# Edge counts of a four-layer GNN kernel by two digits of 80, with the table laid out by nodes through memory

### What does this kernel compute?

```python
edge_index = jnp.stack([src, dst])          # 100000 integers each, 0 <= n < 6250, dst sorted
# layer 0: softmax over the edges of one source, sum over the edges of one target
amax = jax.ops.segment_max(alpha, row, num_segments=n)
asum = jax.ops.segment_sum(jnp.exp(alpha - amax[row]), row, num_segments=n)
out  = jax.ops.segment_sum(msg, col, num_segments=n)
deg  = jax.ops.segment_sum(jnp.ones((row.shape[0],), xl.dtype), col, num_segments=n)
# layers 1 to 3: segment_sum / segment_max over dst in the same way
```

### What was edited?

Both digits now have base 80 (80 x 80 = 6,400 slots). The two digits lie side by side, and one VectorE operation makes both one-hots of a batch, 2 x 80 x 16 elements, where two operations made 128 x 16 and 50 x 16. The matmul's stationary operand is 80 columns wide instead of 128 and its moving operand 80 instead of 50. The table [80, 80] is copied from PSUM, stored to memory as 6,400 words in node order, and loaded back as [128, 50]; the stage ends only when both loads have landed.

```diff
+SIDE = 80
-        self.hi, self.lo = s.sb(name + "hib", [P, NC], BF16), s.sb(name + "lob", [P, NC], BF16)
-        self.oh, self.ol = s.sb(name + "oh", [P, RING2, P, TALLY], BF16), s.sb(name + "ol", [P, RING2, NB, TALLY], BF16)
-        self.table = s.ps(name + "tally", [P, NB])
+        self.pair, self.hot = s.sb(name + "pair", [P, 2, NC], BF16), s.sb(name + "hot", [P, RING2, 2, SIDE, TALLY], BF16)
+        self.table, self.sums = s.ps(name + "tally", [SIDE, SIDE]), s.sb(name + "sums", [SIDE, SIDE])
...
     def offer(self, eng, t):
         for c in self.share(t):
             if c >= RING2:
                 eng.wait_ge(self.tallied, c - RING2 + 1)
-            cols = slice(c * TALLY, (c + 1) * TALLY)
-            v.tensor_tensor(self.oh[:, c % RING2], self.g.steps[:], bc_mid(self.hi[:, cols], P), ALU.is_equal)
-            v.tensor_tensor(self.ol[:, c % RING2], self.g.steps[:, 0:NB], bc_mid(self.lo[:, cols], NB), ALU.is_equal).then_inc(self.offered, 1)
+            shape = [P, 2, SIDE, TALLY]
+            self.nc.vector.tensor_tensor(self.hot[:, c % RING2], self.g.steps[:].unsqueeze(1).to_broadcast(shape),
+                                         self.pair[:, :, c * TALLY:(c + 1) * TALLY].unsqueeze(2).to_broadcast(shape), ALU.is_equal).then_inc(self.offered, 1)
...
             for u in range(TALLY):
-                mm = self.nc.tensor.matmul(self.table[:], self.oh[:, c % RING2, :, u], self.ol[:, c % RING2, :, u], start=False, stop=False)
+                mm = t_.matmul(self.table[:], self.hot[:, c % RING2, 0, :, u], self.hot[:, c % RING2, 1, :, u], start=False, stop=False)
             mm.then_inc(self.tallied, 1)
...
-                for tally, count in zip(tallies, (count_src, count_dst)):
-                    tally.take(eng, count).then_inc(counted, 1)
-                eng.wait_ge(counted, 2)
+                for tally in tallies:
+                    tally.take(eng).then_inc(counted, 1)
                 eng.wait_ge(fetched, 16)
...
                 sp.dma_start(back[:], g.sorted_a.rearrange("(p j) -> p j", j=NC)).then_inc(fetched, 16)
+                for k, tally in enumerate(tallies):
+                    sp.wait_ge(counted, k + 1)
+                    sp.dma_start(g.counts[k].rearrange("(p j) -> p j", j=SIDE), tally.sums[:]).then_inc(summed[k], 16)
+                for k, count in enumerate((count_src, count_dst)):
+                    sp.wait_ge(summed[k], 16)
+                    sp.dma_start(count, by_nodes(g.counts[k].rearrange("(n o) -> n o", o=1))[:, :, 0]).then_inc(laid, 16)
+                sp.wait_ge(laid, 16 * 2)
...
-                g.zero, g.steps = q.sb("zero", [P, U * QROW]), q.sb("steps", [P, P, TALLY], BF16)
+                g.zero, g.steps = q.sb("zero", [P, U * QROW]), q.sb("steps", [P, SIDE, TALLY], BF16)
```

More of the change, by code:

```diff
@@ L321, in digits @@
         chain(v.tensor_copy(key, self.raw))
[L322 to L325, removed]
+        rounded(v, chain, hi, key, 1.0 / SIDE, -(SIDE - 1) / 2.0 / SIDE)
+        chain(v.scalar_tensor_tensor(lo, hi, -float(SIDE), key, ALU.mult, ALU.add))
+        v.tensor_copy(self.pair[:, 0], hi)
+        chain(v.tensor_copy(self.pair[:, 1], lo))
     def share(self, t):
@@ L330, in offer @@
     def offer(self, eng, t):
-        v = self.nc.vector
         for c in self.share(t):
@@ L334, in offer @@
                 eng.wait_ge(self.tallied, c - RING2 + 1)
-            cols = slice(c * TALLY, (c + 1) * TALLY)
-            v.tensor_tensor(self.oh[:, c % RING2], self.g.steps[:], bc_mid(self.hi[:, cols], P), ALU.is_equal)
-            v.tensor_tensor(self.ol[:, c % RING2], self.g.steps[:, 0:NB], bc_mid(self.lo[:, cols], NB), ALU.is_equal).then_inc(self.offered, 1)
+            shape = [P, 2, SIDE, TALLY]
+            self.nc.vector.tensor_tensor(self.hot[:, c % RING2], self.g.steps[:].unsqueeze(1).to_broadcast(shape),
+                                         self.pair[:, :, c * TALLY:(c + 1) * TALLY].unsqueeze(2).to_broadcast(shape), ALU.is_equal).then_inc(self.offered, 1)
     def count(self, pe, t):
+        t_, zero = self.nc.tensor, self.g.zmat[:, 0:SIDE]
         if t == 0:
-            self.nc.tensor.matmul(self.table[:], self.g.zmat[:], self.g.zmat[:, 0:NB], start=True, stop=False)
+            t_.matmul(self.table[:], zero, zero, start=True, stop=False)
         for c in self.share(t):
@@ L344, in count, with take @@
             for u in range(TALLY):
-                mm = self.nc.tensor.matmul(self.table[:], self.oh[:, c % RING2, :, u], self.ol[:, c % RING2, :, u], start=False, stop=False)
+                mm = t_.matmul(self.table[:], self.hot[:, c % RING2, 0, :, u], self.hot[:, c % RING2, 1, :, u], start=False, stop=False)
             mm.then_inc(self.tallied, 1)
         if t == self.turns - 1:
-            self.nc.tensor.matmul(self.table[:], self.g.zmat[:], self.g.zmat[:, 0:NB], start=False, stop=True).then_inc(self.counted, 1)
-    def take(self, eng, count):
+            t_.matmul(self.table[:], zero, zero, start=False, stop=True).then_inc(self.counted, 1)
+    def take(self, eng):
         eng.wait_ge(self.counted, 1)
-        return self.nc.vector.tensor_copy(count, self.table[:])
+        return self.nc.vector.tensor_copy(self.sums[:], self.table[:])
 def pack(v, chain, key, top, low, tmp, sign):
@@ L371, in sort_by_source @@
         ipart, irow = s.sb("ipart", [P, 1], I32), s.sb("irow", [P, P], I32)
-        isteps = s.sb("isteps", [P, P, TALLY], I32)
+        isteps = s.sb("isteps", [P, SIDE, TALLY], I32)
         tmp = s.sb("tmp", [P, WIDE], I32)
@@ L382, in sort_by_source @@
         cleared, zeroed, counted = s.sem("cleared"), s.sem("zeroed"), s.sem("counted")
+        summed, laid = [s.sem(f"summed{k}") for k in range(2)], s.sem("laid")
         fkey = s.sb("fkey", [P, NC])
@@ L400, in _ @@
                 pool.wait_ge(cleared, 1)
-                nc.gpsimd.iota(isteps[:], pattern=[[1, P], [0, TALLY]], base=0, channel_multiplier=0).then_inc(io, 1)
+                nc.gpsimd.iota(isteps[:], pattern=[[1, SIDE], [0, TALLY]], base=0, channel_multiplier=0).then_inc(io, 1)
             @block.vector
@@ L2527, in kernel_body @@
         g.scores0, g.stats = dram("scores0", (NP, 4)), dram("stats", (EP + 1 + P, 8))
-        g.scores_i = dram("scores_i", (NP, 4))
+        g.scores_i, g.counts = dram("scores_i", (NP, 4)), [dram(f"counts{k}", (NP,)) for k in range(2)]
         g.table0, g.table1 = dram("table0", (NP, ROW0)), dram("table1", (NP, D))
```

### What does the profiler show before the change?

How to read it: one execution, slowest core, us unless ns; L and a number is a source line. 1 busy time by engine, 2 the same in 40 slices (tenths; PEclk the granted TensorE clock), 3 DMA queues, 4 the chain that set the end, 5 groups by cost and what they waited for, 6 DMA issues and landing times. The chain is left out here.

```text
span 7044.3 us, 27591 instructions
## 1 busy us (share of the span) xinstructions
PE 1022.3 (15%) x4502; PEld 687.4 (10%) x4502; DVE 4009.2 (57%) x8039; ACT 762.6 (11%) x1695; POOL 4868.6 (69%) x4956
## 2 busy tenths in 40 slices
PE   7520136000000000000067730000000010000000
PEld 5520125000000000000033310000000010000000
DVE  8999997444444443434346677776333463444446
ACT  1013333000000100000045420000000030000002
POOL 0037777677777677777767777777777777777775
PEclk9999669555555555555589975555555555555555
DMA  3054000244444343333349963324333322333332
GB/s 57 1 204 179 2 11 2 59 104 107 109 111 111 97 114 103 104 106 106 91 170 327 329 215 119 114 81 109 103 105 106 106 77 70 105 99 98 102 102 69
DMA packets 556794, 771.99 MB, mean 110 GB/s; under 512 B 122156, under 2 KB 433250, under 8 KB 537034
## 3 DMA queue, kind: packets, MB, share of 16 engines
q0 software_dynamic: 159120, 283.64, 17.2%
q1 hardware_dynamic: 379284, 375.57, 16.5%
q10 hardware_dynamic: 18210, 111.02, 4.1%
HBM read 357.68 MB, written 412.16 MB: 109 GB/s over the span
## 5 line engine op out<-in xcount | busy, mean ns | idle before, releaser
L776 POOL DMA_INDIRECT l3z_rows<-table,l3z_idx x784 | 804.0, 1025 | 249.4 <-issue 238.6
L2473 POOL DMA_INDIRECT l2s_krow<-table_k,l2s_idx x784 | 774.1, 987 | 260.3 <-issue 257.4
L927 POOL DMA_INDIRECT l2z_rows<-proj,l2z_idx x784 | 765.6, 977 | 250.5 <-issue 238.6
L927 POOL DMA_INDIRECT l0z_rows<-table,l0z_idx x784 | 742.6, 947 | 249.1 <-issue 238.6
L927 POOL DMA_INDIRECT l1z_rows<-table,l1z_idx x784 | 739.8, 944 | 248.5 <-issue 238.6
L1916 POOL DMA_INDIRECT first_sj<-scores,first_atdst x544 | 542.2, 997 | 182.1 <-issue 182.1
L2428 PE MATMUL l2s_bank<-l2o_wr,l2s_fed 128*128 128x512 f32 x800 | 381.4, 633 | 117.6 <-ACT l2s_fed L2452 101.0
L960 DVE TENSOR_TENSOR l1z_msg<-l1z_rows,l1z_factors 128x1024 f32<-128x1024 f32 (+1 forms) x50 | 60.0, 1200 | 553.9 <-DMA l1z_rows<-table,l1z_idx 553.9
L960 DVE TENSOR_TENSOR l2z_msg<-l2z_rows,l2z_factors 128x1024 f32<-128x1024 f32 (+1 forms) x50 | 60.0, 1200 | 512.6 <-DMA l2z_rows<-proj,l2z_idx 512.2
L2410 DVE SCALAR_TENSOR_TENSOR l2s_qrow<-l2s_qrow,g_dokeep,l2s_zrow 128x82 f32<-128x82 f32 x1568 | 345.5, 301 | 6.7 <-DMA l2s_qrow<-table_q,l2s_first 6.1
L823 DVE TENSOR_TENSOR l3z_e<-l3z_rows,l3h_sd 128x16 f32<-128x16 f32 (+1 forms) x50 | 9.1, 182 | 553.5 <-DMA l3z_rows<-table,l3z_idx 553.5
(11 more groups left out here) (581 smaller groups left out, 5085.9 us busy)
## 6 DMA issues: line engine op xcount, KB each, us to landing
proj<-l2s_proj ACTq DMA_DIRECT2D x100, 1024.0 KB
spread_q<-prep_zero SPq DMA_DIRECT2D x98, 656.0 KB
l2s_zrow<-spread_q SPq DMA_DIRECT2D x98, 656.0 KB, 4.2
prefix<-l0z_acc SPq DMA_DIRECT2D x196, 256.0 KB, 3.1
prefix<-l1z_acc SPq DMA_DIRECT2D x196, 256.0 KB
prefix<-l2z_acc SPq DMA_DIRECT2D x196, 256.0 KB
prefix<-l3z_acc SPq DMA_DIRECT2D x48, 1040.0 KB, 4.2
l0z_rows<-table,l0z_idx POOLq DMA_INDIRECT x784
```

The costliest lines, as they stand in the source:

```text
L776: nc.gpsimd.indirect_dma_start(out=rows[:, k % RING, u, :], out_offset=None, in_=table, in_offset=bass.IndirectOffsetOnAxis(ap=idx[:, lo + ...
L927: nc.gpsimd.indirect_dma_start(out=rows[:, k % RING, c * (hi - lo) + u, :], out_offset=None, in_=table, in_offset=bass.IndirectOffsetOnAxi ...
L2473: nc.gpsimd.indirect_dma_start(out=krow[:, h, u, :], out_offset=None, in_=g.table_k, in_offset=bass.IndirectOffsetOnAxis(ap=idx[:, h, u:u ...
```

### How long did it take before?

| | before |
|---|---|
| time, median of 3 runs | 7051.96 us |
| profiled execution, its own time | 7046.07 us |
| its span | 7044.3 us |
| VectorE busy in the span | 4009.2 us (57%) |
| GpSimd busy | 4868.6 us (69%) |
| TensorE busy, weight load busy | 1022.3 us, 687.4 us |
| stage with the counts | 114 us to 438 us of the span |
| VectorE busy from 175 to 215 us, in that stage | 38.53 of 40 us |
| TensorE weight load busy in the same 40 us | 22.06 us |
| granted TensorE clock there | 1.00 |

### Faster or slower?

The edit cost 0.62% of the run time.

The changed kernel takes 7093.05 us (median of 8 runs, 7091.54 to 7102.28) where the kernel before takes 7051.25 us (8 runs): a ratio of 1.0062, 95% interval 1.0051 to 1.0073. It was forecast at 7030 us; it is some 42 us slower. The profiled execution has a span of 7088.9 us, against 7044.3 us.

The account below looks back on a forecast made before the run. The prediction took VectorE to bound the counts' stage, TensorE close behind. From 7052 us it took off 23 for the stage and added 1.5 for the detour through memory: about 7030 us, range 7018 to 7046.

Parts of the forecast that it names:

- What bounds the stage: Stage with the counts: VectorE bounds it, with TensorE close behind; VectorE already waits 0.38 us on the two-deep ring.
- VectorE's work: Counts' compares: one of 2560 elements takes 1.49 us, costs 1.40 instead of 1.62 us a batch; 21.6 us less over 98.
- TensorE's pace: Counts' matmuls: from about 102 ns each to about 85 ns, so that about 23 us of gain arrive.
- its other two branches: Counts' matmuls: pace following the sum of columns, about 92 ns, some 16 us arrive; pace staying at 102 ns, some 6.
- The detour through memory: End of the counts' stage: an added store and load of the tables cost 1 to 2 us.
- What the stage loses, the kernel loses: Second sort and gathers start behind the stage's barrier, so what the stage saves, the kernel saves.
- The way to the other side: Counts' compare: four-dimensional broadcast halves its rate, 2.8 us a batch, about 115 us more, 7167 us; any slower result 0.08.

### Why was the prediction wrong?

The change made the kernel 42 us slower (7093.05 against 7051.25 us), and the forecast was 23 us less in the stage and 1.5 us more for the new detour. Main cause: TensorE reads both operands of the counts' matmul with a step of 16 elements from column to column. At that step a moving column costs 1.9 to 2.0 ns, and a stationary column 1.9 ns when 80 or 96 are loaded, but not when all 128 are. The change took the moving operand from 50 to 80 columns and the stationary one from 128 to 80, and each of these two alone is enough to raise the pace from 102 to 153 ns a matmul. VectorE, which fills a ring of two buffers, then waited 77.5 us for TensorE instead of 9.4 us.

- *What bounds the stage.* "VectorE bounds it, with TensorE close behind" held for the kernel before. The change turned it round.
- *VectorE's work: one compare of 1.49 us, started every 1.40 us, 21.6 us less in 98 batches.* Right. The compare took 1.49 us. With both operands read as neighbouring elements, and VectorE's work as in the change, the waits were 4.5 us and the stage ended 28.3 us earlier than before, 75.9 us earlier than with the change; the kernel took 7018.56 us, ratio 0.9954 (0.9937 to 0.9971). The gain that was forecast, and some us more, is there for a TensorE that keeps up.
- *TensorE's pace: about 85 ns, at worst 102.* This is the step that failed. The forecast let the pace follow the stationary width or the sum of columns, and as both shrink (128 to 80, 178 to 160), it could only fall or stay. Neither rule holds here: the pace rose to 153 ns. The reads of the two operands overlap, and the slower one sets the pace. The kernel before does not show that by itself: its 102 ns fit 128 stationary columns at 0.8 ns as well as 50 moving ones at 2.0 ns. The runs tell them apart. With the stationary operand back at 128 columns and the moving one at 80, the pace was 154 ns and the kernel took 7107.38 us, ratio 1.0071. With the moving operand back at 50 and the stationary one at 80, it was 153 ns. With 96 stationary columns it was 182 ns. In the kernel before, cutting only the stationary operand from 128 to 80 columns gave 153 ns, and the stage ended 49.8 us later. With 128 stationary columns at the step of 16 and the 80 moving columns read as neighbours, it was 67 ns at the high clock and at most 74 at the low one, and the gain arrived (7022.33 us in one run, beside 7051.99 us for the kernel before). The forecast gives no working for its other two branches, 16 us at 92 ns and 6 us at 102 ns; by pace alone (1.47 and 1.63 us a batch, against 1.62 us and the 9.4 us of waits) they would be some 24 and 8 us, which does not bear on the miss.
- *The detour through memory: 1 to 2 us.* Right: 1.0 us, from the copy out of PSUM to the barrier's end (9.76 against 8.76 us).
- *What the stage loses, the kernel loses.* Right, nearly: the stage ended 47.6 us later, the profiled execution 44.6 us later, the medians lie 41.8 us apart. Where the last few us come back was not tracked down.
- *The way to the other side: a compare at half its rate.* It did not happen (1.49 us for 2560 elements), and the way that the time did take, a TensorE slower on fewer columns, was not among the rivals.

The ring of two could not help. 16 matmuls at 153 ns are 2.4 us a batch, and 1.40 us of compares cannot hide them for longer than two batches; the waits begin with each table's third batch of a turn. Over a longer stretch TensorE is not full, 28.42 us busy of the 40 from 175 to 215 us, so a deeper ring might hide the slow matmuls behind the sorting that follows; it was not tried.

The Trainium skill, "TensorE: Matmul & The Clock Gate", section "Weight-path perf modes — Fast Weight Load (FWL) and DoubleRow", says that the fast load is on when there are 128 weights of a type other than FP32, packed or strided. The runs agree: strided, 128 columns load in 67 ns, 80 in 153 and 96 in 182 ns. The Trainium skill, "SBUF — State Buffer", section "Door 1: The DMA port swizzle", says that consecutive accesses to one 16-byte line run at full bandwidth and that each access that crosses to a new line pays a penalty. Every column here lies 32 bytes from the last, and going to neighbouring elements took 80 by 80 columns from 153 to 43 ns, which agrees; no run tried a step in between, so the size of the line is not shown here.

Left open: a kernel that lays the one-hots out with neighbouring columns and counts the right pairs. The runs with neighbouring columns read the same tiles in another order and so count other pairs; what the other layout costs VectorE, which now writes and broadcasts along the inner 16, was not tried. Nor was a step of 2, 4 or 8 elements.

### What carries over to other kernels?

Price a small matmul by each operand by itself, its columns and the step between them, and take the slower one; here the sum of columns told nothing, and one pace in a trace fits two explanations until one width is varied. Before narrowing a stationary operand that is read at a step below 128 columns, or widening a moving one that is read at a step, compare the new pace with the producer's: here 102 ns a matmul hid behind VectorE and 153 ns did not. Where an engine is "close behind" the one that bounds, the sum of a change is the sum on both.

### What did the runs show of the hardware?

- bf16 operands read at a step of 16 elements: 2.0 ns a moving column (50 in 102 ns), 1.9 ns a stationary one (80 in 153, 96 in 182 ns). Read as neighbours, 80 by 80 columns took 43 ns in all at the granted clock 1.00.
- 128 stationary columns at that step load faster (67 ns) than 80 (153 ns). The 48 columns that were added came from the neighbouring one-hot, so they cost VectorE nothing.
- The strided load of 128 columns, beside 80 neighbouring moving columns, hardly follows the clock: sixteen took 1.08 us in a stretch at the granted clock 1.00 and 1.12 us in one at 0.50. With both operands read as neighbours, sixteen loads of 80 columns did follow it: 0.69 us at 1.00, 1.14 us at 0.50. The two are alike at 0.50, so there the moving columns may set both, and the strided load itself takes 70 ns at most.
- With both operands read as neighbours TensorE was busy 16.82 us of the 40 from 175 to 215 us, where the kernel before had 23.61; the granted clock there was 0.67 on the mean instead of 1.00, and the kernel still got faster, since VectorE set the pace there.
